# Attention scores of a graph network: the maxima one step later than the scores

### What does this kernel compute?

```python
x = x * jax.lax.rsqrt(ms + EPS) * rms_w
x = x @ W_down
xl = (x @ Wl).reshape(n, H, D)          # H = 4 heads, D = 64
xr = (x @ Wr).reshape(n, H, D)
msg = xl[src] + xr[dst]
act = jnp.where(msg > 0, msg, NEG_SLOPE * msg)
e = jnp.einsum('ehd,hd->eh', act, att)
m = jax.ops.segment_max(e, dst, num_segments=n)
p = jnp.exp(e - m[dst])
denom = jax.ops.segment_sum(p, dst, num_segments=n)
alpha = p / (denom[dst] + 1e-16)
out = jax.ops.segment_sum(alpha[..., None] * xl[src], dst, num_segments=n)
...
```

### What was edited?

TensorE does `widen(s - 1)` behind `turn(s)`, VectorE does `tops(s - 2)` in step s, masks are made one quad less ahead, and ScalarE's `spread` starts one batch later.

```diff
-            for q in range(QUADS):
-                if q < BATCHES:
-                    turn(q)
-                widen(q)
+            for s in range(QUADS + 1):
+                if s < BATCHES:
+                    turn(s)
+                if s:
+                    widen(s - 1)
...
-                if b > CHUNKS[0][1]:
-                    spread(b - CHUNKS[0][1] - 1)
+                if b > CHUNKS[0][1] + 1:
+                    spread(b - CHUNKS[0][1] - 2)
                 copy(b)
-            for q in range(BATCHES - CHUNKS[0][1] - 1, QUADS):
+            for q in range(BATCHES - CHUNKS[0][1] - 2, QUADS):
                 spread(q)
...
-            for q in range(RA - 1):
+            for q in range(RA - 2):
                 keep_away(q)
...
-            for s in range(QUADS + 1):
+            for s in range(QUADS + 2):
                 if s < BATCHES:
                     add_up(s)
-                if s:
-                    tops(s - 1)
-                if s + RA - 1 < QUADS:
-                    keep_away(s + RA - 1)
+                if s >= 2:
+                    tops(s - 2)
+                if s + RA - 2 < QUADS:
+                    keep_away(s + RA - 2)
                 if s < BATCHES:
                     score(s)
```

### What did one profiled run look like?

How to read it: one execution, slowest core, us unless ns; L and a number is a source line. 1 busy time by engine, 2 the same in 40 slices (tenths; PEclk the granted TensorE clock), 3 DMA queues, 4 the chain that set the end, 5 groups by cost and what they waited for, 6 DMA issues and landing times. The chain is left out here.

```text
span 3600.4 us, 58435 instructions
## 1 busy us (share of the span) xinstructions
PE 2969.6 (82%) x17260; PEld 2422.6 (67%) x17260; DVE 2133.5 (59%) x3865; ACT 1750.6 (49%) x3559; POOL 1450.7 (40%) x1529
## 2 busy tenths in 40 slices
PE   0899973337665699999999977977987895999998
PEld 0799971113344699999999955755655574888887
DVE  7566656776461566555555522752672475777777
ACT  0565640001132344444444434754664573777777
POOL 0677417660073222222222255357237432333333
PEclk9999995555587899999999999999999997999999
DMA  0555544331354233333333233343343343333433
GB/s 12 158 153 158 155 132 124 111 106 43 112 156 147 94 123 121 122 119 119 117 120 117 97 100 96 124 133 106 103 139 111 97 142 121 149 150 149 152 150 138
DMA packets 245996, 438.66 MB, mean 122 GB/s; under 512 B 36572, under 2 KB 165382, under 8 KB 245846
## 3 DMA queue, kind: packets, MB, share of 16 engines
q1 hardware_dynamic: 158966, 288.02, 24.4%
q0 software_dynamic: 29920, 64.64, 6.6%
q10 hardware_dynamic: 56960, 84.07, 6.4%
HBM read 279.34 MB, written 157.06 MB: 121 GB/s over the span
## 5 line engine op out<-in xcount | busy, mean ns | idle before, releaser
L1214 POOL TENSOR_TENSOR mid_x_buf<-mid_x_buf,mid_bd_b 128x256 f32<-128x256 f32 x320 | 238.3, 778 | 654.1 <-ACT mid_xn L1341 654.1
L1976 POOL TENSOR_TENSOR post_x1o<-post_x1b,post_bb_b 128x1024 f32<-128x1024 f32 x80 | 192.4, 2405 | 379.3 <-DMA post_x1b<-x1b_rows 379.3
L1579 PE MATMUL sum_bank<-sum_h_src,sum_sel_l 128*128 x1056 | 266.1, 397 | 92.0 <-SPq L1548 56.5
L1559 POOL DMA_INDIRECT sum_h_src<-h_rows,packed x294 | 281.8, 958 | 89.4 <-issue 85.9
L1796 POOL TENSOR_TENSOR layer_z<-layer_z,weights_nb_b 128x256 f32<-128x256 f32 x240 | 171.8, 749 | 339.5 <-DVE layer_z L1840 339.5
L1579 PEld LDWEIGHTS sum_bank<-sum_h_src,sum_sel_l 128*128 128x128 f32 x1056 | 193.4, 193 | 166.0 <-issue 144.1
L1608 DVE TENSOR_TENSOR sum_sel_l<-iota_row,pointers 128x512 f32<-128x512 f32 x132 | 91.0, 693 | 286.2 <-PE sum_bank L1579 275.1
L1470 DVE TENSOR_TENSOR mid_hidT_lo<-mid_hid,mid_hidT_hi 128x256 fp32r<-128x256 f32 x160 | 89.2, 557 | 246.1 <-ACT mid_hidT_hi L1356 246.1
L1706 PE MATMUL layer_a_ps<-layer_zT,weights_wa 128*128 128x512 f32 x480 | 217.7, 597 | 1.3 <-DVE layer_aT_lo L1810 1.3
L577 DVE TENSOR_TENSOR pre_xT_lo<-pre_xT_ps,pre_xT_hi 128x1024 fp32r<-128x1024 f32 x80 | 98.0, 1224 | 163.4 <-ACT pre_xT_hi L512 163.4
L1159 PE MATMUL mid_w_ps<-mid_xnT_hi,mid_w_hi 128*128 128x256 f32 x1280 | 182.7, 285 | 1.3 <-DVE mid_xnT_lo L1434 0.9
(11 more groups left out here) (275 smaller groups left out, 7980.1 us busy)
## 6 DMA issues: line engine op xcount, KB each, us to landing
x1b_rows<-mid_x_buf ACTq DMA_DIRECT2D x80, 512.0 KB, 3.4
post_x1b<-x1b_rows SPq DMA_DIRECT2D x80, 512.0 KB, 3.5
pre_x_buf<-in_x_dram SPq DMA_DIRECT2D x79, 512.0 KB, 3.8
mid_x_buf<-in_x_dram SPq DMA_DIRECT2D x79, 512.0 KB, 4.3
out_dram<-post_x1o SPq DMA_DIRECT2D x78, 512.0 KB, 2.6
layer_h_row<-h_rows SPq DMA_DIRECT2D x60, 512.0 KB, 4.3
h_rows<-rows SPq DMA_DIRECT2D x60, 512.0 KB, 3.2
scores_prow<-pair_pointers SPq DMA_DIRECT2D x44, 256.0 KB, 3.4
```

Of the source, the lines that this page charges most:

```text
L1214: ins = nc.gpsimd.tensor_tensor(x_buf[:, s, n:n + HID], x_buf[:, s, n:n + HID], bd2_b[:, n:n + HID], ALU.add)
L1559: pool.indirect_dma_start(out=h_src[:, i, :], out_offset=None, in_=h_dram, in_offset=bass.IndirectOffsetOnAxis(ap=env.packed[:, i, 0:1], a ...
L1579: nc.tensor.matmul(bank[:, bass.ds(tile & (BANKS - 1), 1), 0:HID], sel[:, k // QUAD % R, u, :], h_src[:, bass.ds(item, 1), :], start=False ...
L1976: nc.gpsimd.tensor_tensor(x1o[:, r, :], x1b[:, u % RB, :], bb_b[:], ALU.add).then_inc(x1o_done.sem, 1)
```

### What were the times without the change?

| | before |
|---|---|
| time, median of 3 runs | 3603.28 us (3601.64 to 3609.62) |
| profiled execution's own time | 3602.55 us |
| span of the profiled execution | 3600.4 us |
| first matmul of a widening starts | 551.3 us |
| last maxima start | 934.5 us |
| busy, share of the span: PE, DVE, ACT, POOL | 82%, 59%, 49%, 40% |

### What happened to the run time?

About level: a run takes 0.45% less time than it did.

The changed kernel takes 3587.73 us (median of 6 runs, 3585.41 to 3591.67), against 3604.18 us for the kernel before (6 runs): 16.45 us less, a ratio of 0.9955 with a 95% interval of 0.9945 to 0.9965.

The account below looks back on a forecast made before the run. The prediction took a 25-step loop as bound by a VectorE-TensorE round trip, and a 19-quad tail by TensorE. Gains of 2.6 and 15.1 us, less 3.6, net about 14: 3589 us, range 3584 to 3598.

Parts of the forecast that it names:

- VectorE is not freed: Loop: maxima still wait for a widening queued behind the turn that waits for newest scores; wait 2.22 to about 1.5 us.
- The 0.72 of a step: Loop: TensorE's wait for ScalarE's copy goes, so a step falls from 12.38 to about 11.66 us; 21 steps gain 15.1.
- The start: Steps 1 to 3 gain about 2.6 us together: step 1 loses two maxima, step 2 still starts when its gathers land.
- The tail: Quads after the scores end, bound by TensorE: one quad more, 4.3 us, less 0.72 for the last copy, gives back 3.6.
- All of it reaches the end: After this stage: the next starts behind a barrier, so the whole net gain of about 14 us reaches the kernel's end.
- The way to a slower time: Loop: loading item numbers after the turn takes the whole 0.72, steps gain nothing; 3605 us; slower by over 0.2%: chance 0.03.

### Why the forecast of the time was right, and two of its terms too small

The cause of the 16.45 us is one wait on TensorE. Before the change it turned the newest scores and then stood still until ScalarE had copied them, 0.72 us in each step of a loop that is one chain: turn, widening, maxima, scores, next turn. The change widens the quad before, whose scores have long been copied. With this wait alone put back, the changed kernel took 3608.67 us, no faster than the kernel before, which took 3604.81 us beside it. With the order before kept and the wait taken away, by widenings that read the scores of the batch before at fixed places and so compute other maxima, it took 3586.13 us.

- *The time:* forecast 3589, in a range of 3584 to 3598; measured 3587.73.
- *VectorE is not freed:* the prediction said that the maxima go on waiting, for a widening that stands behind the newest turn, about 1.5 us in place of 2.22. They waited 1.45. That it is TensorE's order which keeps this wait was shown by putting that order back and leaving the maxima late: a step fell to 10.27 us, and the time to 3555.4 us. The Trainium skill says the like of TensorE's queue (PSUM — Partial Sum Buffer, "Engine vs sequencer instructions"): matmuls start and complete in program order. The trace agrees: the widening follows 0.53 us behind the start of a turn that had waited 6.46 us for the scores.
- *The 0.72 of a step was too small.* That term stood for 21 steps from the fourth turn to the last, and gave 15.1 us; these steps gained 18.46 (259.86 less 241.40 us), 0.88 each. The idle time before the widening was taken for the gain, but its start moved by 0.79 (1.32 to 0.53 us behind the start of the turn), 16.6 us in 21 steps. VectorE's work and waits fill these steps, so its account adds up to the whole. It waited 17.3 us less for widenings (48.7 in place of 66.0), but 1.1 us more ahead of the sums of its batches (5.6 in place of 4.5). The second of the three casts to bf16 took 1.1 us less over the 21 steps (5.91 in place of 7.03: it takes 0.17 or 0.36 us at a time, and why is not shown), the masks 0.2 less. The last 0.96 us is four scans over finished maxima. Before, VectorE did them at 841.13 us, ahead of the last turn at 847.27; now they come at 831.03, behind the last turn at 824.85. There, in the tail, VectorE has time to spare: in its timeline below, it waits for a widening again after them.
- *The start was too small as well:* 2.6 us forecast for steps 1 to 3, 3.59 measured (37.48 less 33.89). Step 1 lost its maxima and step 2 waited for its gathers, as forecast; but batch 2 was ready at 563.22 in place of 563.97 us, 0.38 earlier as counted from the first turn, which itself moved by 0.37. The prediction took that time as fixed. From there to the turn of batch 2 it took 8.69 us in place of 11.02, as the maxima, which had waited 0.81 and 0.92 us for their widenings, no longer waited, and step 3 gained 0.88. The 2.6 was forecast for three steps together, so the shortfall cannot be laid to one of them.
- *The tail:* forecast 3.6 us lost, measured 3.5 (90.79 less 87.27): one quad of 4.3 more, the last copy's wait less.
- *All of it reaches the end:* the next stage's first matmul moved by 18.9 us (945.92 to 927.02), as much as the last maxima, so the gain passed the barrier whole.
- *The way to a slower time* that the prediction named, the loading of a quad's item numbers coming out from behind the copy, did not show: the widening's weight load starts at 640.87 us, 0.52 behind the start of its turn, and the row of its first matmul shows no idle time.

VectorE's timeline after, at the start of the tail, with the scans (L877) between two maxima:

```profile
829.77 1.22 DVE L868 TENSOR_REDUCE scores_top<-scores_wide 128x8 f32<-128x1024 f32 x1 [0.92 <-PE scores_wide L772]
831.03 0.96 DVE L877 TENSOR_TENSOR_SCAN scores_carried<-scores_gate,scores_carried,scores_top 128x48 f32<-128x48 f32 x4
...
834.07 1.23 DVE L868 TENSOR_REDUCE scores_top<-scores_wide 128x8 f32<-128x1024 f32 x1 [0.56 <-PE scores_wide L772]
```

As measured, the terms give 0.37 (an earlier first turn) + 3.59 + 18.46 - 3.5 = 18.9 us in the profiled executions, where 14 was forecast. The medians differ by 16.45; from the last maxima on, the same code varied by 7.7 us between executions, so the prediction came nearer to the measured time than its terms to theirs, and that closeness is luck.

### What carries over to other kernels?

Where engines hand work round in a ring, as here, taking a result one step later paid only for the wait that it left out of the ring, the 0.72 us for the copy. Look at what stands ahead of the producer in its own queue: here the delayed widening was put behind a turn that waits for the newest work, so its consumer went on waiting, 1.45 us a step in place of 2.22. Delaying the consumer alone, with the producer's order untouched, took 49.4 us off the time, about three times as much, until the next limit, the gathers.

### What did the runs show of the hardware?

In the tail after the change TensorE is busy 85.00 of 85 us, and its granted clock stays at 0.50, the lower of its two levels, 1.2 GHz; the row of the tail before shows 0.50 too, and the loop after the change, where TensorE is busy 92.41 of 220 us (560 to 780 us), has the same. The Trainium skill says that activity releases the throttle (TensorE: Matmul & The Clock Gate, Part 1, "What's actually happening"). These rows do not agree with that, and they decide here. What keeps the clock low in this stage was not tried.
